# State-space loop of a hybrid transformer: two wide difference instructions, clip on ScalarE, and the inter-chunk product accumulated in PSUM with pre-multiplied growth rows

### What is the reference?

```python
A_dt = (dt * A)...                                  # per head and token
A_cum = jnp.cumsum(A_dt, axis=-1)                   # within a chunk
L = jnp.exp(_segsum(A_dt))                          # exp(A_cum[l] - A_cum[s]), s <= l
Y_diag = einsum('bzlhn,bzshn,bhzls,bzshp->bzlhp', Cc, Bc, L, xch)
decay_states = jnp.exp(A_cum[..., -1:] - A_cum)
states = einsum('bzlhn,bhzl,bzlhp->bzhpn', Bc, decay_states, xch)
prev = ...                                          # state at the start of the second chunk
Y_off = einsum('bzlhn,bzhpn,bhzl->bzlhp', Cc, prev, jnp.exp(A_cum))
Y = (Y_diag + Y_off) + hs * D
g = Y * silu(gate); out = rmsnorm_per_group(g) * norm_w @ out_proj.T
```

### What does the change do?

One instruction per half, Relu on ScalarE, one bank for both products.

`differences` becomes two VectorE instructions of 128x1024 with the per-token value broadcast; the clip becomes a Relu with scale -1 on ScalarE, and the exponential gets scale -1. The growth rows are broadcast to all 128 partitions, twice as many bytes, and VectorE multiplies them with `cb_off` one step ahead (`grow`). `outputs` accumulates the inter-chunk product on the same bank, with K = 128 and 64 output partitions per matmul. `from_state`, `scale_off`, `add_off` and the buffers `off_s` and `sq` go away.

```diff
             def outputs(n, k, h):
                 pe.wait_ge(skip_added, n * 2 + h + CREDIT)
                 pe.wait_ge(g_done, n * 4 + 2 * h + 2 + CREDIT)
+                pe.wait_ge(xdec_done, n + 1 + CREDIT)
+                pe.wait_ge(grown, n + 1 + CREDIT)
                 for t in range(4):
+                    b, second = (4 * h + t) // 2, t % 2 == 1
                     for e in range(2):
                         last = nc.tensor.matmul(b_y[64 * e:64 * e + 64, t * P:(t + 1) * P],
                                                 xdt[k][:, 4 * h + t, 64 * e:64 * e + 64],
-                                                g_t[e][:, t * P:(t + 1) * P], start=True, stop=True)
+                                                g_t[e][:, t * P:(t + 1) * P], start=True, stop=not second)
+                    for e in range(2 if second else 0):
+                        last = nc.tensor.matmul(b_y[64 * e:64 * e + 64, t * P:(t + 1) * P],
+                                                xdec[k][:, b, 64 * e:64 * e + 64],
+                                                grow_k[k][:, e, b * P:(b + 1) * P], start=False, stop=True)
                 last.then_inc(y_ready, 2)
...
             def decays(n, k):
-                for u in range(4):
-                    act.wait_ge(diff_done, n * 4 + u + 1 + CREDIT)
-                    a = acum_k[k][:, u % 2, (u // 2) * HALF:(u // 2 + 1) * HALF]
-                    nc.scalar.activation(a, a, ACT.Exp).then_inc(decay_done, 1)
+                halves = [acum_k[k][:, :, h * HALF:(h + 1) * HALF] for h in range(2)]
+                for h, a in enumerate(halves):
+                    act.wait_ge(diff_done, n * 4 + 2 * h + 2 + CREDIT)
+                    nc.scalar.activation(a, a, ACT.Relu, scale=-1.0).then_inc(clip_done, 1)
+                for h, a in enumerate(halves):
+                    act.wait_ge(clip_done, n * 2 + h + 1)
+                    nc.scalar.activation(a, a, ACT.Exp, scale=-1.0).then_inc(decay_done, 2)
...
             def differences(n, k):
-                for u in range(4):
-                    h, e = u // 2, u % 2
-                    for t in range(4):
-                        col = AC_ + 2 * (4 * h + t) + e
-                        a = acum_k[k][:, e, (4 * h + t) * P:(4 * h + t + 1) * P]
-                        last = nc.vector.tensor_scalar(a, a, steps_k[k][:, col:col + 1], 0.0, ALU.subtract, ALU.min)
-                    last.then_inc(diff_done, 1)
+                for h in range(2):
+                    a = acum_k[k][:, :, h * HALF:(h + 1) * HALF].rearrange("p e (t l) -> p e t l", l=P)
+                    at_s = steps_k[k][:, AC_ + 8 * h:AC_ + 8 * h + 8].rearrange("p (t e) -> p e t", e=2)
+                    nc.vector.tensor_tensor(a, a, at_s.unsqueeze(3).to_broadcast([P, 2, 4, P]), ALU.subtract
+                                            ).then_inc(diff_done, 2)
...
+            def grow(n, k):
+                dve.wait_ge(grow_landed[k], (n - k) * 8 + 16)
+                nc.vector.tensor_tensor(grow_k[k][:, :, :], grow_k[k][:, :, :],
+                                        cb_off[:, :, :].rearrange("p b l -> p (b l)").unsqueeze(1)
+                                        .to_broadcast([P, 2, HALF]), ALU.mult).then_inc(grown, 1)
...
                 skip(n, k, 0)
...
-                scale_off(n, k)
-                add_off(n, 0)
...
                 elif ahead:
+                    grow(n + 1, 1 - k)
                     differences(n + 1, 1 - k)
```

More of the change, by code:

```diff
@@ L947, in state_space @@
     acum_k = [sb(f"acum_slot{k}", [P, 2, TOK]) for k in range(2)]
-    grow_k = [sb(f"grow_slot{k}", [P, HALF]) for k in range(2)]
+    grow_k = [sb(f"grow_slot{k}", [P, 2, HALF]) for k in range(2)]
     xdt = [sb(f"xdt{k}", [P, TT, P]) for k in range(2)]
@@ L951, in state_space @@
     g_t = [sb(f"g_t{u}", [P, HALF]) for u in range(2)]
-    off_s = sb("off_scaled", [P, NB, P])
     y = [sb(f"y{h}", [P, HALF]) for h in range(2)]
     gated = sb("gated", [P, GP, TOK])
-    sq = sb("sq", [P, HALF])
     sq_sum = sb("sq_sum", [P, TOK])
@@ L969, in state_space @@
     wo_turned, wo_taken = sem("wo_turned"), sem("wo_taken")
-    diff_done, decay_done, g_done, y_ready, off_ready = (
-        sem(n) for n in ("diff_done", "decay_done", "g_done", "y_ready", "off_ready"))
+    diff_done, decay_done, g_done, y_ready, grown = (
+        sem(n) for n in ("diff_done", "decay_done", "g_done", "y_ready", "grown"))
+    clip_done = sem("clip_done")
     acum_landed = [sem(f"acum_landed{k}") for k in range(2)]
     grow_landed = [sem(f"grow_landed{k}") for k in range(2)]
-    skip_added, off_scaled, y_full = sem("skip_added"), sem("off_scaled_done"), sem("y_full")
+    skip_added = sem("skip_added")
     gate_done, sq_step, sq_cleared, sq_done = sem("gate_done"), sem("sq_step"), sem("sq_cleared"), sem("sq_done")
@@ L987, in _ @@
         def _(sp):
-            for s in (half_ready, act_done, diff_done, g_done, y_ready, off_ready, skip_added, y_full,
-                      gate_done, off_scaled, wo_taken, wo_turned, w_lo, *bank_free, off_taken,
+            for s in (half_ready, act_done, diff_done, g_done, y_ready, grown, skip_added,
+                      gate_done, wo_taken, wo_turned, w_lo, *bank_free, off_taken,
                       out_added, out_ready, xdec_done, sq_done):
@@ L1047, in load_rows @@
                              .partition_broadcast(P)).then_inc(acum_landed[k], 16)
[L1048 to L1052, removed]
+                sp.dma_start(grow_k[k][:, :, :], grow_rows[n if isinstance(n, int) else ds(n, 1)]
+                             .rearrange("e t -> (e t)" if isinstance(n, int) else "a e t -> (a e t)")
+                             .partition_broadcast(P)).then_inc(grow_landed[k], 16)
             def load_out_and_rows(g, j, k):
@@ L1057, in load_out_and_rows @@
                 sp.wait_ge(skip_added, n * 2 - 2 + CREDIT)
-                sp.wait_ge(off_scaled, n - 1 + CREDIT)
                 load_rows(n, k)
@@ L1121, in turn_out @@
                 last.then_inc(wo_turned, 1)
[L1123 to L1130, removed]
             def outputs(n, k, h):
@@ L1198, in step @@
                     multiply(1, tile + 1, 0)
-                if first:
-                    pe.wait_ge(off_taken, g + 1 + CREDIT)
-                from_state(n, k)
                 if ahead:
@@ L1227, in tail @@
                 pe.wait_ge(rstd_done, g + 1)
-                pe.wait_ge(off_scaled, g * GP + GP + CREDIT)
                 for t in range(TT):
@@ L1295, in cb_off_copy @@
                 act.wait_ge(cb_ready, g * 3 + 3)
-                act.wait_ge(off_ready, g * GP + CREDIT)
+                act.wait_ge(grown, g * GP + CREDIT)
                 nc.scalar.activation(cb_off[:, :, :].rearrange("p b l -> p (b l)"), b_l[:, :], ACT.Copy
@@ L1419, in differences @@
                 dve.wait_ge(slots_ready, n + 1)
-                for u in range(4):
-                    h, e = u // 2, u % 2
-                    for t in range(4):
-                        col = AC_ + 2 * (4 * h + t) + e
-                        a = acum_k[k][:, e, (4 * h + t) * P:(4 * h + t + 1) * P]
-                        last = nc.vector.tensor_scalar(a, a, steps_k[k][:, col:col + 1], 0.0, ALU.subtract, ALU.min)
-                    last.then_inc(diff_done, 1)
+                for h in range(2):
[3 more added lines that the diff above has]
+                                            ).then_inc(diff_done, 2)
             def skip(n, k, h):
                 dve.wait_ge(y_ready, n * 4 + 2 * h + 2 + CREDIT)
-                dve.wait_ge(gate_done, n * 2 - 2 + h + 1 + CREDIT)
+                dve.wait_ge(sq_done, n * 2 - 2 + h + 1 + CREDIT)
                 nc.vector.scalar_tensor_tensor(y[h][:, :], hs[k][:, h * HALF:(h + 1) * HALF],
@@ L1477, in prologue @@
                 cut(1, 5)
+                dve.wait_ge(off_taken, 1 + CREDIT)
+                grow(0, 0)
                 differences(0, 0)
@@ L1487, in step @@
                     skip(n - 1, 1 - k, 1)
-                    add_off(n - 1, 1)
                 if ahead:
@@ L1497, in step @@
                     add_taps(cv + 1, t0 + GROUPS, 0)
-                scale_off(n, k)
-                add_off(n, 0)
-                if ahead and bc:
                     add_taps(cv + 1, t0 + GROUPS, 1)
                 elif ahead:
+                    grow(n + 1, 1 - k)
                     differences(n + 1, 1 - k)
@@ L1509, in tail @@
                 skip(n, 1, 1)
-                add_off(n, 1)
                 if more:
@@ L1527, in tail @@
                     if t == 0 and more:
+                        dve.wait_ge(off_taken, g + 2 + CREDIT)
+                        grow(n + 1, 0)
                         differences(n + 1, 0)
@@ L1560, in decayed_inputs @@
                 pool.wait_ge(xdt_done, n * 2 + 2)
-                pool.wait_ge(off_ready, n - 1 + CREDIT)
+                pool.wait_ge(skip_added, n * 2 - 2 + CREDIT)
                 nc.gpsimd.tensor_tensor(
@@ L1579, in gate_and_square @@
```

(6 more changed lines are left out.)

### What does the profiler show before the change?

How to read it: one execution, slowest core, us unless ns; L and a number is a source line. 1 busy time by engine, 2 the same in 40 slices (tenths; PEclk the granted TensorE clock), 3 DMA queues, 4 the chain that set the end, 5 groups by cost and what they waited for, 6 DMA issues and landing times. The chain is left out here.

```text
span 3053.9 us, 62177 instructions
## 1 busy us (share of the span) xinstructions
PE 2747.6 (90%) x19032; PEld 1664.2 (54%) x19032; DVE 2242.5 (73%) x3690; ACT 1860.5 (61%) x2969; POOL 1574.0 (52%) x1650
## 2 busy tenths in 40 slices
PE   6899999999999998548898998998989989999967
PEld 3466666666666665225555555555555555555543
DVE  3577777677776674449969879789698797896964
ACT  2599999999999994136535545455365454553531
POOL 2266666666666663107717447267175472671751
PEclk7799999999999999779999999999999999999978
DMA  3100000000000000222303213223033131231311
GB/s 77 59 17 21 21 16 21 16 21 21 16 21 16 21 27 1 21 83 98 124 24 127 86 58 106 62 86 117 27 123 100 54 111 62 86 107 37 111 39 42
DMA packets 166143, 174.17 MB, mean 57 GB/s; under 512 B 58256, under 2 KB 123792, under 8 KB 157904
## 3 DMA queue, kind: packets, MB, share of 16 engines
q1 hardware_dynamic: 166096, 173.59, 18.1%
HBM read 166.27 MB, written 7.27 MB: 57 GB/s over the span
## 5 line engine op out<-in xcount | busy, mean ns | idle before, releaser
L667 POOL TENSOR_TENSOR probs_l<-probs,probs_h 128x512 f16<-128x512 f32 x512 | 591.9, 1157 | 433.3 <-ACT probs_h L827 433.3
L868 DVE TENSOR_REDUCE neg_max<-bank 128x2 bf16<-128x512 f32 x512 | 339.8, 683 | 218.6 <-PE bank L706 214.7
L1098 PE MATMUL bank<-xT_hi,w_in_h 128*128 128x512 f16 x1152 | 447.8, 389 | 28.3 <-DVE conv L1399 28.3
L1098 PE MATMUL bank<-xT_lo,w_in_h 128*128 128x512 f16 x1152 | 446.6, 388 | 0.0
L1098 PE MATMUL bank<-xT_hi,w_in_l 128*128 128x512 f16 x1152 | 444.4, 386 | 0.0
L1399 DVE SCALAR_TENSOR_TENSOR conv<-bank,chan,conv 128x510 f32<-128x510 f32 (+2 forms) x480 | 351.2, 744 | 56.1 <-ACT conv L1264 27.5
L1425 DVE TENSOR_SCALAR acum_slot<-acum_slot,steps_slot 128x128 f32<-128x128 f32 x1024 | 367.9, 435 | 0.0
L827 ACT ACTIVATE probs_h<-probs 128x512 f16<-128x512 f32 x512 | 322.5, 630 | 25.8
L1573 POOL TENSOR_TENSOR g_t<-acum_slot,cb_diag 128x512 f32<-128x512 f32 x256 | 330.4, 1312 | 12.9 <-PE bank L1138 10.4
L1555 POOL COPY steps_slot<-steps 128x40 f32 (+1 forms) x64 | 13.9, 217 | 600.5 <-DVE xdt L1410 599.6
L822 ACT ACTIVATE probs<-bank 128x512 f32<-128x512 f32 x512 | 300.4, 587 | 5.0 <-POOL probs_l L667 1.1
(11 more groups left out here) (258 smaller groups left out, 6486.8 us busy)
## 6 DMA issues: line engine op xcount, KB each, us to landing
acum_slot<-acum_rows SPq DMA_DIRECT2D x64, 1024.0 KB, 4.9
in_raw<-_L_attn_b_in_proj_w_dram SPq DMA_DIRECT2D x128, 256.0 KB, 4.4
rope_raw<-in_L_attn_a_Wq_rope_dram SPq DMA_DIRECT2D x64, 256.0 KB, 2.9
out_raw<-L_attn_b_out_proj_w_dram SPq DMA_DIRECT2D x64, 256.0 KB, 4.8
grow_slot<-grow_rows SPq DMA_DIRECT2D x128, 128.0 KB, 5.0
in_raw_first<-_L_attn_b_in_proj_w_dram SPq DMA_DIRECT2D x16, 256.0 KB, 4.8
content_slot<-qc_rows SPq DMA_DIRECT2D x64, 48.0 KB
x_resid<-in_L_attn_a_x_dram SPq DMA_DIRECT2D x1, 2048.0 KB, 10.5
```

Of the source, the lines that this page charges most:

```text
L667: nc.gpsimd.tensor_tensor(probs_p[u][1][:, :, :].rearrange("p t q -> p (t q)"), probs[u % 2][:, :], probs_p[u][0][:, :, :].rearrange("p t ...
L868: nc.vector.tensor_reduce(neg_max[u % 4][:, :], s_bank[u % 2][:, :] .rearrange("p (t k) -> p t k", t=2), AX.X, ALU.max, negate=True).then_ ...
L1098: last = nc.tensor.matmul(b_proj[h][:, :], x, w, start=i == 0, stop=i == len(passes) - 1)
```

### How long did it take before?

| what | value |
|---|---|
| span of the profiled execution | 3053.9 us |
| median of the timed runs | 3054.93 us |
| TensorE busy over the span | 2747.6 us (90%) |
| VectorE busy | 2242.5 us (73%) |
| ScalarE busy | 1860.5 us (61%) |
| GpSimd busy | 1574.0 us (52%) |
| `scale_off` on VectorE, 128x512 from PSUM | mean 686 ns |
| `weigh` on GpSimd, 128x512 | mean 1310 ns |
| `from_state` in one step, TensorE | 1.05 us for its 8 records |
| `outputs` of one half, TensorE | 1.09 us for its 16 records |
| `acum_slot` load, 1024 KB | 4.9 us from issue to landing |

### What did the forecast say?

VectorE stops being the limit and a dependence loop from outputs to decayed inputs bounds the step: 16.4 us, about 17.1 with hand-overs, against 18.04. That saves 50 us over some 56 steps, tails perhaps 5: 3000 us, range 2960 to 3045.

### What happened to the run time?

Change in run time: +0.23%.

The changed kernel takes 3061.4 us (median of 7 runs, 3057.51 to 3062.94) against 3053.27 us for the kernel before, run beside it: a ratio of 1.0023, 95% interval 1.0012 to 1.0034. It is slower by about 8 us, where 55 us faster was forecast. The profiled execution has a span of 3055.8 us; that of the kernel before has 3053.9 us, so the two traces differ by 1.9 us only.

What follows compares the result with a forecast made beforehand.

Steps and rivals of the forecast that it cites:

- VectorE was the limit and would stop being it: Steady step: VectorE, busy 17.52 of 18.04 us, loses 8.5 us, gains 3.6 to 6.9, falling to roughly 13 to 16 us.
- 1.2 to 2.3 us for each wide instruction: VectorE: each of three added instructions with 1024 elements per partition takes 1.2 to 2.3 us, 3.6 to 6.9 in all.
- TensorE's work would stay equal: TensorE, steady step: the 1.05 us of the state product come back as the same amount inside the outputs.
- The loop that takes over: Steady step: outputs, second projection, gate, clips, table load, exponential, weighings, decayed inputs make 16.4 us, about 17.1 with hand-overs.
- forecast 0.9 us a step: Steady step goes from 18.04 to about 17.1 us: 0.9 us on some 56 steps, 50 us.
- Contention was taken as a price on VectorE's busy time: VectorE's wide instructions: the best rate is not counted on, since an addition of 256 elements takes 0.91 us beside GpSimd.
- The tails were to give 5 us: Tails of the groups: shorter tails give perhaps 5 us more, beside 50 us from the steps.
- The clip as such: ScalarE: two clips added; four instructions at about 1.06 us replace four at 0.63; exponential waits behind clips and 1.28 us load.
- The strongest way to the other side: Steps: VectorE-GpSimd contention and late exponentials bring the loop to 18.4 us, about 3075 us; slower by over 0.2%: chance 0.09.

### Why was the prediction wrong?

**The measured outcome and its main cause.** The kernel took 3061.4 us against 3053.27 us. The steps did become shorter, by 38 us in all, but the last steps of the groups and their tails became longer by 40 us, because both the work on ScalarE (clips, table load, exponentials) and the growth product on VectorE (`grow`) were placed in front of instructions that others wait for and that need nothing of them. Three runs that only exchange the order of the same work show it: the second exponential behind the next step's first tap gave 3001.3 us, clips and exponentials later in the tail 3033.2 us, `grow` behind the differences instead of in front of them 2973.2 us.

Of the 61 us between the forecast of 3000 us and the result, 12 lie in the steps (50 us of gain forecast, 38 measured) and 45 in the last steps and tails (5 us shorter forecast, 40 us longer measured). The rest cannot be placed: the parts are read from the profiled executions, which differ by 2 us where the medians differ by 8. Difference of each kernel's profiled execution from that of the kernel before:

| kernel | from the last step of a group to the end of its output projection, seven groups | everything else |
|---|---|---|
| changed | +40 us | -38 us |
| kernel before with wide differences and clips alone | +24 us | -68 us |
| kernel before with accumulated product and growth rows alone | +8 us | +5 us |
| changed, second exponential behind the next first tap | +27 us | -83 us |
| changed, clips and exponentials later in the tail | +14 us | -34 us |
| changed, `grow` behind the differences | +14 us | -93 us |

The two halves of the change do not add up. By themselves the wide differences with the clips gain 44 us (3011.2 us) and the accumulated product costs 17 us (3072.7 us); on top of the wide differences it costs 50 us. In a steady step that is 0.66 us, 32 us in all: the two wide differences take 4.51 us instead of 3.43 us, because without the additions on VectorE GpSimd is never held up and works all through them, while `grow` takes 1.37 us of the loop in place of 1.71 us for scaling and addition. So `grow` costs the step nothing that the old product did not cost; it stands at the wrong place of it. Most of the rest, about 15 us, lies in the tails: TensorE waits 3.05 us for the third output tile instead of 1.91 us, and runs 1.7 us behind it at a lower clock in four of seven.

**VectorE was the limit and would stop being it: right.** It was busy 17.52 of 18.04 us in a step and is busy 14.55 of 17.69 us. The range given for it, 13 to 16 us, held, and so did 1.2 to 2.3 us for each wide instruction: the differences take 2.25 us each beside GpSimd and 1.17 us without it, `grow` 1.46 us.

**TensorE's work would stay equal: right.** 15.80 us a step before, 15.68 us after. The doubled bytes of the growth rows held nothing up either: `grow` never waited more than 0.1 us for them.

**The loop that takes over: the wrong one. This is the first step that failed.** The prediction summed a loop over outputs, second projection, gate, clips, exponential, weighings and decayed inputs and got 17.1 us. That loop had 1.17 us to spare: in a steady step ScalarE, done with gate, weight cut and first clip, stood idle for 1.17 us until the second difference was ready. The loop that held waits neither for TensorE nor for GpSimd: differences 4.5, second clip 1.06, table load 1.28, two exponentials 1.9, first tap 0.8, taps and the weight cuts 5.9, skip 0.65, `grow` 1.4 us, 17.7 with the hand-overs. It closes through ScalarE's program order alone: the next step's first tap reads nothing of the exponentials, it only stands behind them. Issuing one of the two exponentials behind that tap took the step from 17.74 to 16.79 us and the kernel to 3001.3 us. Of the forecast 0.9 us a step 0.5 us came. That the two sums, 17.1 and 17.7 us, lie so near each other is luck: they share only the second clip, the table load and the first exponential.

**Contention was taken as a price on VectorE's busy time, not as a part of the loop.** While VectorE was the limit, its busy time was what counted; once it is not, the same lengthening counts only where it stands in the loop, and there in full. With most of GpSimd's gating of one half left out, the differences took 3.43 instead of 4.51 us and the step 16.65 instead of 17.73 us (medians). The Trainium skill, "SBUF — State Buffer", section "Who interferes with whom", says that a VectorE instruction with two SBUF inputs contends with a GpSimd instruction that reads SBUF, and calls the ports that the two engines share an exclusive lock. The trace agrees: a GpSimd product of 8 columns took 0.20 us alone and 1.18 us beside a difference that takes 1.17 us alone.

**The tails were to give 5 us and took 40: the second step that failed, and by far the dearer one.** No sum stood behind the forecast of shorter tails. The last step and the tail took 5.85 us more in each of seven groups. In the last step VectorE waits 2.8 us for ScalarE's first tap, which comes behind both exponentials, where it had not waited, and the output projection starts 1.8 us later, 3.4 us in two groups in which the clock fell. In the tail the two clips, the table load and the exponentials stand in ScalarE's order in front of the third tile's high part, 5.5 us together; before, the table load was through by then and each exponential followed its own differences, so that ScalarE was idle again 1.10 us before the tile. `grow` delays the start by another 1.1 us. TensorE waits 3.05 us for that tile where it waited 0.24 us. In four of seven tails the next tile then took 7.2 to 7.3 us instead of 5.6 us, and in just these four the granted clock was 0.76 or 0.77 in the 7 us behind the wait, a mean between 1.2 and 2.4 GHz; in the other three it was 1.00. With the clips and exponentials moved one and two tiles later the kernel took 3033.2 us, 28 us less.

**The clip as such.** It was priced right: 1.06 us for 1024 columns, and it brings no table load of its own, as there is still one load in front of the exponentials, 64 in both kernels. The Trainium skill, "ScalarE: Activation LUTs", section "Table sets: the hidden batching unit", says that relu is in every table set; the trace agrees, since the clip runs straight behind the weight cut. What was not seen is that the clip takes the load out of its hiding place. Before, the load stood directly behind the weight cut and ran beside the differences; now it stands behind both clips, and its 1.28 us stand in the loop and in the tail. The prediction had them in its sum, but for another loop. No run moved the load back in front of the clips.

**The strongest way to the other side** was named in the prediction as contention together with late exponentials, at 18.4 us a step and 3075 us. The ingredients were right, and the chance of 0.09 far too low. But the steps stayed at 17.74 us, and the time came out slower for the tails; that it came near this case is luck.

Left open: why the granted clock falls in some of the tails with the same 3 us wait and not in others. The division of the product's 50 us between steps and tails is read from traces; its parts were not switched off one by one.

### What carries over to other kernels?

When the busiest engine loses work, look for the next loop before summing gains: follow each in-order queue, and ask what stands behind a long instruction that does not need it. A piece of work belongs behind the instruction that others wait for, at the place where its engine idles: exchanging two VectorE instructions was worth 88 us here, and taking 165 us of work off VectorE, placed as it was, nothing. Work moved to an engine with idle time is free only where that idle time lies, and it must be placed anew in every stage: here the tails took back all that the steps had gained. Before an instruction goes in front of one that needs a table load, look whether the load was hidden in a wait.

### What did the runs show of the hardware that was not expected?

- Sixteen 128x128 subtractions on VectorE took 3.22 us with GpSimd idle, 6.03 us in the kernel before and 7.1 or 8.1 us when they started beside GpSimd's products; two 128x1024 ones took 2.35 us and 4.5 us. In the kernel before GpSimd lost little by it: its three products beside the narrow subtractions took 1.32, 1.11 and 1.33 us, against 1.27, 1.04 and 1.27 us elsewhere. Beside the wide ones the first two took 2.25 and 1.72 us. So the narrow form costs VectorE more and GpSimd less.
- A GpSimd instruction of 8 columns that meets a wide VectorE instruction ends when that one ends: it took 1.18 and 0.88 us instead of 0.20 us.
- In the tails of the changed kernel TensorE was idle for the same 3.05 us seven times; four times 7 us at a granted clock of 0.76 or 0.77 followed, three times 1.00. In most steps it waited 1.95 to 2.01 us for the decayed inputs; behind such a wait came 4 us at 0.59 in the last step of one group (1912.70 to 1916.70) and 4 us at 1.00 in the step from 1852.88 on (1859.53 to 1863.53).
